# Sums and products of an RWKV scan on GpSimd instead of TensorE and VectorE, with a new order of calls

**Profile.** The page is one execution under the profiler, slowest core; times in us unless marked ns, Lnnn a source line. Parts: engine busy times, 40 slices in busy tenths (PEclk is TensorE's granted clock), DMA queues, the critical chain, the costliest instruction groups (busy, mean ns, idle before and its releaser), DMA issues. The chain is left out here.

```text
span 356.2 us, 5851 instructions; the slowest of 8 cores (347.8 to 356.2 us)
## 1 busy us (share of the span) xinstructions
PE 335.6 (94%) x2030; PEld 201.9 (57%) x2030; DVE 322.0 (90%) x460; ACT 257.5 (72%) x449; POOL 38.5 (11%) x86
## 2 busy tenths in 40 slices
PE   7999999999999999998999999889999997966995
PEld 7844899978776747864757796333233332221333
DVE  5648699999789999999899999999899997999996
ACT  1046995786677378987678792787898978865774
POOL 9102015030000100000001000000100000000031
PEclk9957999899999999999999999999999999999999
DMA  7995035429900552019601120023522010210265
GB/s 185 242 242 145 3 60 134 95 50 170 195 4 2 82 124 62 2 38 191 208 2 22 25 45 9 7 29 67 125 35 29 0 22 1 46 33 19 36 75 104
DMA packets 9429, 26.40 MB, mean 74 GB/s; under 512 B 2292, under 2 KB 2900, under 8 KB 8824
## 3 DMA queue, kind: packets, MB, share of 16 engines
q1 hardware_dynamic: 6944, 18.53, 20.8%
q0 software_dynamic: 2448, 7.47, 14.1%
q10 hardware_dynamic: 8, 0.02, 0.0%
HBM read 13.37 MB, written 5.90 MB: 54 GB/s over the span
## 5 line engine op out<-in xcount | busy, mean ns | idle before, releaser
L629 PE MATMUL bank<-w_qk,conv_a 128*128 128x192 f32 x288 | 58.0, 338 | 0.0
L629 PE MATMUL bank<-w_qk,conv_b 128*128 128x192 f32 x288 | 55.5, 330 | 0.0
L629 PEld LDWEIGHTS bank<-w_qk,conv_a 128*128 128x128 f32 x288 | 47.5, 191 | 12.0 <-issue 9.7
L629 PEld LDWEIGHTS bank<-w_qk,conv_b 128*128 128x128 f32 x288 | 49.0, 193 | 0.0
L1546 DVE SCALAR_TENSOR_TENSOR v_conv<-mix_space,vec,v_conv 96x2048 f32<-96x2048 f32 x14 | 32.8, 2344 | 0.5 <-ACT v_conv L1149 0.4
L1546 DVE SCALAR_TENSOR_TENSOR v_conv<-kv_space,vec,v_conv 96x2048 f32<-96x2048 f32 x14 | 32.7, 2338 | 0.0
L1681 DVE TENSOR_TENSOR_SCAN den<-keep_space,den,gain_space 128x512 f32<-128x512 f32 x24 | 30.7, 1278 | 2.1 <-ACT gain_space L1251 1.7
L1655 DVE TENSOR_TENSOR_SCAN top<-derived,top,bank 128x512 f32<-128x512 f32 x24 | 30.7, 1279 | 1.4 <-issue 0.7
L1705 DVE TENSOR_TENSOR_SCAN num<-keep_space,num,gain_space 128x512 f32<-128x512 f32 x24 | 30.7, 1280 | 0.6
L464 POOL DMA_DIRECT2D out_dram<-v_conv x14 | 11.3, 842 | 147.1 <-DVE v_conv L1791 147.1
L1172 ACT ACTIVATE qk_sb<-bank 128x384 f32<-128x384 f32 x32 | 15.6, 488 | 14.8 <-PE bank L629 11.5
(11 more groups left out here) (226 smaller groups left out, 667.0 us busy)
## 6 DMA issues: line engine op xcount, KB each, us to landing
xy<-x_dram SPq DMA_DIRECT2D x8, 384.0 KB, 9.2
out_dram<-v_conv POOLq DMA_DIRECT2D x14, 192.0 KB, 4.0
conv_c<-x_dram SPq DMA_DIRECT2D x12, 128.0 KB, 4.9
v_conv<-ring_space POOLq DMA_DIRECT2D x2, 768.0 KB, 9.5
out_dram<-xy SPq DMA_DIRECT2D x1, 1536.0 KB, 8.6
conv_a<-x_dram SPq DMA_DIRECT2D x8, 144.0 KB, 3.3
conv_b<-x_dram SPq DMA_DIRECT2D x8, 144.0 KB, 3.7
out_dram<-xy SPq DMA_DIRECT2D x1, 1152.0 KB, 7.1
```

The source lines that it names most:

```text
L629: ins = mm(acc, rows, weight, start=(b == 0), stop=(b == 6))
```

**Starting point.**

| | before |
|---|---|
| median of 3 runs | 352.64 us (352.25 to 358.18) |
| span of the profiled execution, slowest core | 356.2 us (cores 347.8 to 356.2) |
| PE busy | 335.6 us (94%) |
| DVE busy | 322.0 us (90%) |
| ACT busy | 257.5 us (72%) |
| POOL busy | 38.5 us (11%) |
| matmul of 128x512 f32 by a 128x128 identity (L760) | 618 ns mean |

**Reference program.**

```python
x = x + L0(_gn(x))      # group norm, 1x1 conv, depthwise 3x3, channel attention, 1x1 conv
x = x + L1(_gn(x))      # group norm, then:

k, v, r = xs @ Wk.T, xs @ Wv.T, xs @ Wr.T
def step(carry, kv_t):                       # over T = 4096 tokens, forward and backward
    p, q, o = carry
    no = max(o, u + kt); A = exp(o - no); Bw = exp(u + kt - no)
    y = (A * p + Bw * vt) / (A * q + Bw)
    no2 = max(w + o, kt); A2 = exp(w + o - no2); B2 = exp(kt - no2)
    return (A2 * p + B2 * vt, A2 * q + B2, no2), y
h = sigmoid(r) * 0.5 * (x_fwd + x_bwd)
out = (layernorm(h) * ln_g + ln_b) @ Wo.T
```

**Change tried.** GpSimd makes all 23 sums (12 of image 0, 11 of image 1) into `keep`, and all 23 products; the tail of the last step stays on VectorE. TensorE's identity matmuls for the sum are gone. `value_scan` waits for the `num` of the step before it and for an even older sum instead of the last one. Before it clears borders, GpSimd waits for its own sums and products. The calls of the four engines are put into a new order, and the second-last output chunks of image 1 wait for `y` instead of `part`.

```diff
-PE_NUMERATORS = (0, 11)
-        numer_bank = bank[0:2]
...
         def _(pool):
+            issued = {"numer": 0, "part": 0}
...
+                for name, made in issued.items():
+                    if made:
+                        pool.wait_ge(S[name], made)
...
+            def numerator(n, *steps):
+
+                for s in steps:
+                    if s:
+                        pool.wait_ge(S["numer"], count(n, "numer", s))
+                    pool.wait_ge(S["num"], count(n, "num", s + 1))
+                    pool.wait_ge(S["bonus_v"], count(n, "bonus_v", s + 1))
+                    nc.gpsimd.tensor_tensor(keep[s % SLOTS], bonus_v[s % 2][:, :], halves(num, s)[0], ALU.add).then_inc(S["numer"], 1)
+                    issued["numer"] = count(n, "numer", s + 1)
+
+            def divide(n, *steps):
+                for s in steps:
+                    p, j = divmod(s, PASS)
+                    d, a = rise[s % SLOTS], keep[s % SLOTS]
+                    pool.wait_ge(S["numer"], count(n, "numer", s + 1))
+                    pool.wait_ge(S["inverse"], count(n, "inverse", s + 1))
...
+                    nc.gpsimd.tensor_tensor(to, a, d, ALU.mult).then_inc(S["part"], 1)
+                    issued["part"] = count(n, "part", s + 1)
...
+            numerator(0, 8)
+            divide(0, 8)
+            numerator(0, 9)
+            divide(0, 9)
...
+            add_mix(0, 2)
+            numerator(1, 7)
+            divide(1, 6, 7)
+            numerator(1, 8)
+            add_mix(0, *range(3, 7))
+            divide(1, 8)
+            add_mix(0, 7)
...
         def _(pe):
...
-            def numerator(n, *steps):
-
-                for s in steps:
-                    pe.wait_ge(S["num"], count(n, "num", s + 1))
-                    pe.wait_ge(S["bonus_v"], count(n, "bonus_v", s + 1))
...
-                    acc = numer_bank[s % 2]
-                    mm(acc[:, :], ident_full, bonus_v[s % 2][:, :], start=True, stop=False)
-                    mm(acc[:, :], ident_full, halves(num, s)[0], start=False, stop=True).then_inc(S["numer"], 1)
...
                     if n and c in (6, 7):
-                        pe.wait_ge(S["part"], count(n, "part", STEPS - 1))
+                        pe.wait_ge(S["y"], count(n, "y", NC))
...
         def _(dve):
...
-                    m, e = (n, s) if s else (0, STEPS)
-                    if s or n:
+                    if s:
+                        dve.wait_ge(S["num"], count(n, "num", s))
+                    m, e = (n, s - s % 2) if s >= 2 else (0, STEPS - 1 + s)
+                    if s >= 2 or n:
                         dve.wait_ge(S["numer"], count(m, "numer", e))
...
-            def numerator(n, *steps):
-
-                for s in steps:
-                    if s:
-                        dve.wait_ge(S["numer"], count(n, "numer", s))
-                    dve.wait_ge(S["num"], count(n, "num", s + 1))
-                    dve.wait_ge(S["bonus_v"], count(n, "bonus_v", s + 1))
-                    TT(keep[s % SLOTS], bonus_v[s % 2][:, :], halves(num, s)[0], ALU.add).then_inc(S["numer"], 1)
-
-            def divide(n, *steps):
-                for s in steps:
...
-                    TT(to, numer_bank[s % 2][:, :] if s < PE_NUMERATORS[n] else a, d, ALU.mult).then_inc(S["part"], 1)
...
```

More of the change, by code:

```diff
@@ L435, in zero_borders @@
                         done += 1
+                pool.wait_ge(S["zeroed"], count(n, "zeroed", done))
             def add_taps(n, half, *taps):
@@ new lines, in divide @@
+            def divide(n, *steps):
[4 more added lines that the diff above has]
+                    pool.wait_ge(S["inverse"], count(n, "inverse", s + 1))
+                    if p == 0:
+                        to = place(forward, j)
+                        if n:
+                            pool.wait_ge(S["gated"], count(0, "gated", ORDER.index(j) + 1))
+                            pool.wait_ge(S["b2"], count(0, "b2", 16 * PASS))
+                        else:
+                            pool.wait_ge(S["v_conv"], count(0, "v_conv", HALVES * VALUE_TAPS))
+                    else:
+                        to = place(backward, s - PASS)
+                        if n:
+                            pool.wait_ge(S["mixed"], count(0, "mixed", ORDER.index(2 * PASS - 1 - (s - PASS)) + 1))
+                            pool.wait_ge(S["f2"], count(0, "f2", 16 * PASS))
+                        else:
+                            pool.wait_ge(S["v_conv"], count(1, "v_conv", HALVES * VALUE_TAPS))
+                            pool.wait_ge(S["v_sum"], count(1, "v_sum", 16 * HALVES * SIDE))
+                    nc.gpsimd.tensor_tensor(to, a, d, ALU.mult).then_inc(S["part"], 1)
+                    issued["part"] = count(n, "part", s + 1)
@@ L477, in _ @@
             zero_borders(1, 1)
+            numerator(0, 0)
+            divide(0, 0)
             zero_borders(1, 2)
+            numerator(0, 1)
+            divide(0, 1)
+            numerator(0, 2, 3)
+            divide(0, 2)
             add_taps(1, 1, 0)
+            numerator(0, 4)
+            divide(0, 3)
+            numerator(0, 5)
+            divide(0, 4)
             zero_borders(1, 3)
-            add_mix(0, *range(8))
+            divide(0, 5)
+            numerator(0, 6)
+            divide(0, 6)
+            numerator(0, 7)
+            divide(0, 7)
+            numerator(0, 8)
+            divide(0, 8)
+            numerator(0, 9)
+            divide(0, 9)
+            numerator(0, 10)
+            divide(0, 10)
+            numerator(0, 11)
+            divide(0, 11)
+            numerator(1, 0)
+            divide(1, 0)
+            numerator(1, 1)
+            divide(1, 1)
+            numerator(1, 2)
+            divide(1, 2)
+            add_mix(0, 0, 1)
+            numerator(1, *range(3, 6))
+            divide(1, 3, 4)
+            numerator(1, 6)
+            divide(1, 5)
+            add_mix(0, 2)
[5 more added lines that the diff above has]
+            add_mix(0, 7)
+            numerator(1, 9)
+            divide(1, 9)
+            numerator(1, 10)
+            divide(1, 10)
             add_mix(1, *range(6))
@@ L816, in output @@
                        start=True, stop=True).then_inc(S["o"], 1)
-            warm(*range(34))
-            tap_weights(0, 1, 2)
+            warm(*range(23))
+            tap_weights(0, 1)
+            warm(*range(23, 32))
+            tap_weights(2)
+            warm(*range(32, 35))
+            tap_weights(3, 4)
+            warm(35)
             group_deviation(0)
+            group_variance(0)
             group_mean(0)
-            group_variance(0)
-            tap_weights(3, 4)
+            qk_1x1(0)
             qk_bias()
-            qk_1x1(*range(4))
-            warm(34)
-            qk_1x1(4)
+            qk_1x1(*range(1, 7))
             value_bias(0)
-            qk_1x1(5, 6, 7)
-            value_1x1(0, *range(5))
+            qk_1x1(7)
+            value_1x1(0, 0, 1)
             out_weights()
[L832 to L835, removed]
+            value_1x1(0, *range(2, 7))
+            conv(0, *range(7))
+            gram(0, 0)
+            conv(0, 7)
             group_deviation(1)
-            gram(0, 0)
-            conv(0, 6, 7, 8)
+            value_1x1(0, 7)
             group_variance(1)
             gram(0, 1, 2)
+            conv(0, *range(8, 11))
+            value_1x1(1, 0)
             group_mean(1)
[L842 to L845, removed]
+            value_1x1(1, 1)
             value_bias(1)
-            value_1x1(1, 3)
             gram(0, 3, 4)
-            conv(0, 12, 13)
-            value_1x1(1, 4)
+            value_1x1(1, 2)
+            conv(0, 11, 12)
+            value_1x1(1, *range(3, 6))
+            conv(0, *range(13, 16))
             gram(0, 5)
[L852 to L858, removed]
+            turn(0, 16, 17)
+            gram(0, 6, 7)
+            turn(0, *range(18, 22))
+            gram(0, 8, 9)
             turn(0, 22, 23)
-            gram(0, 9, 10)
+            gram(0, 10)
             turn(0, *range(24, 28))
@@ L894, in _ @@
             keys(0, 2)
-            receptances(0, 1)
-            gram(1, 1)
+            conv(1, 8, 9)
             values(0, 2)
-            conv(1, 8)
+            keys(0, 3)
+            conv(1, 10)
+            receptances(0, 0, 1)
             values(0, 3)
[L900 to L904, removed]
             keys(0, 4)
-            conv(1, 12, 13)
+            gram(1, 4)
+            conv(1, *range(11, 14))
@@ L921, in _ @@
-            gram(1, 8)
-            keys(0, 7)
+            receptances(0, 6, 7)
+            keys(0, 6)
+            conv(1, 16, 17)
+            values(0, 6)
+            keys(0, 7)
+            conv(1, 18, 19)
+            gram(1, 7)
             values(0, 7)
-            gram(1, 9)
-            conv(1, 20)
+            conv(1, 20, 21)
+            gram(1, 8, 9)
             keys(0, 8)
-            conv(1, 21)
             values(0, 8)
@@ L930, in _ @@
             keys(0, 9)
```

(262 more changed lines are left out.)

323 lines of the change are left out of this document (121 added, 202 removed).

**Outcome.** Slower: a run takes 9.2% more time than it did.

The changed kernel takes 384.87 us (384.46 to 385.37, 4 runs), the kernel before 352.69 us beside it: 1.092 times as long, 95% interval 1.090 to 1.094, slower by 32 us. Forecast were 344 us (331 to 360) and a faster kernel.

What follows compares the result with a forecast made beforehand. The prediction took VectorE to set the pace from about 110 us on, TensorE a close second: 352.6 - 17 (saving) + 8 (contention) = 343.6, rounded to 344 us, with 331 to 360 us for 8 times in 10.

Steps and rivals of the forecast that it cites:

- strongest rival: VectorE's and GpSimd's SBUF accesses largely exclude each other, stretching scans and products beyond 23.5 us, ending near 362 us; slower: 0.23.
- a quarter of that bound: Contention at SBUF between GpSimd and VectorE: 8 us taken as likeliest, between nothing and 31 us.
- the bound: Upper limit of contention: every GpSimd operation holds VectorE about 1 us in two of three cases, 46 x 0.67 = 31 us.
- The saving of 17 us: Twelve sums and 23 products leave VectorE, nearly always busy there; some 17 us of their 23.5 us could leave the span.
- the cut from 23.5 to 17 us: Allowance for TensorE, a close second with about 322 us of work left: 17 of VectorE's 23.5 us counted, giving 336 us.
- The estimate of 0.9 to 1.4 us: Length of one GpSimd operation, from a memset's 0.47 us per 512-column stream, with two read streams beside a written one.
- 41 to 64 us in all: GpSimd's 46 operations together, said to fit into 200 us in which it is nearly idle.

**Why the prediction was wrong.**

**Main cause: GpSimd's tensor operations and VectorE's instructions with two SBUF inputs exclude each other, for a whole instruction.** With each of GpSimd's 46 sums and products replaced by five memsets, which read nothing and keep it nearly as busy (67.8 us for 81.1), and all else as in the changed kernel, the time was 353.9 us against 384.9 us, and VectorE was busy 301.9 us against 333.8 us, with about the same idle time. The stretch of 31.9 us on VectorE accounts for 31 of the 32 us of the loss. How much of a stretch reaches the time depends on the order of calls: with the order of the kernel before, 30.3 us of it cost 22.3 us (380.0 us with the reads, 357.7 us without).

The prediction named this exclusion as its strongest rival, and bounded its price at 31 us, 46 operations that hold VectorE for about 1 us in two cases of three. That is what came out, and near in both factors: 35 of VectorE's instructions were stretched beside the 46 operations, by 0.92 us in the mean, and 31.9 / 46 is 0.69 us for each operation. But it then took 8 us as likeliest, "a quarter of that bound", with no row to support the quarter. That is the step that failed first. No row of the kernel before could show the price, since GpSimd did only memsets and DMA issues there; without one, nothing spoke for the lower part of the range between nothing and the bound. Even with the bound the sum would have been 352.6 - 17 + 31 = 366.6 us, since a second step failed.

The Trainium skill, page "SBUF — State Buffer", section "SBUF: two separate sides", states that the pair of ports shared by the two engines "is an **exclusive lock**, not a bandwidth split", and names VectorE's operations with two SBUF inputs, against a GpSimd operation that reads SBUF. The traces agree: a one-column product that needs 0.15 us took 0.91 us and ended 0.01 us behind GpSimd's operation; scans with one input in PSUM stayed at 1274 ns (1279 before); with memsets on GpSimd the kept term `bonus_v` took 666 ns (665 before); with copies there, which read one tensor, it took up to 1035 ns.

**The saving of 17 us was wrong too.** The prediction took it that VectorE sets the pace from about 110 us on, so that 17 of the 23.5 us taken from it would leave the span. The work did leave: with memsets in place of the sums and products VectorE was busy 301.9 us, 20.1 us less than before. (23.5 us is the sum of the instructions' lengths, but neighbouring records overlap: one of 0.67 us is followed by the next after 0.59 us.) The time did not follow. With the memsets and the new order of calls the kernel took 353.9 us, with the memsets and the old order 357.7 us, both above the 352.7 us of before. In the first of these two the chain of work that ended last lies 73% in TensorE and 10% in VectorE, and VectorE idles 50.6 us, where core 3 of the kernel before idled 28.6 us: the 20 us came back as waits. The kernel before had VectorE at 28.42 and TensorE at 29.97 of 30 us in one stretch: with two engines so close, the cut from 23.5 to 17 us was far too small. With the old order VectorE idled 56.4 us, and TensorE, without its identity matmuls, ran from 270 to 330 us at a granted clock of 0.80 and 0.67 instead of 1.00 and 0.96. What share the clock has in that is open.

So the sum, from measured terms: 352.7 us, plus 1.2 us (the saving, the waits it turned into and the new order together), plus 31 us (exclusion), 384.9 us; the prediction had 352.6 - 17 + 8.

**GpSimd's durations.** The estimate of 0.9 to 1.4 us was right for an operation alone (1.26 us at the least) and wrong for one that meets VectorE: 1.76 us in the mean, 4.33 us at the most, as it stood behind four of VectorE's instructions. "41 to 64 us in all" came to 81.1 us.

**The new order of calls was not priced at all.** It is the smaller part: with the old order of TensorE, ScalarE and VectorE the move alone took 380.0 us, 5 us less. Two pieces of it were tried alone in the changed kernel. TensorE's old opening gave 378.5 us (6.4 us less): in the new one the matmuls of the first group norm stand behind two more tap weights and warming matmuls, and VectorE's first convolution starts at 28.96 instead of 23.01 us. VectorE's squared norms of image 1 moved ahead of one scan step gave 380.0 us (4.9 us less): with them behind it, TensorE pauses 3.96 us at 225 us, and its granted clock is then 0.50 to about 250 us. The two pieces come to more than the 5 us of the whole order; they were not run together, and the rest of the new order may gain. With memsets in place of GpSimd's sums and products the new order was the better one, 353.9 against 357.7 us.

**What to carry to other kernels.**

Before moving an elementwise operation from VectorE to GpSimd, add up VectorE's instructions with two SBUF inputs in that stretch: where they fill it, each GpSimd operation that reads SBUF can hold VectorE (here for 0.69 us for each of 46, 31.9 us against 20 us saved, and 22 to 31 us of it reached the time), while memsets left VectorE's instructions as long as before. Where the pace is shared by two engines that are both some 90% busy or more, work taken off one of them isn't a saving until a run with the work left out shows it. And a pause of TensorE may be dearer than its length: one of 3.96 us was followed here by more than 20 us at half the clock, though what that costs was not measured by itself.

**What the runs showed of the hardware.**

- A GpSimd sum or product of 128x512 f32 takes 1.26 us at the least, a copy 0.61 us, a memset 0.52 us; on VectorE the sum takes 0.68 us.
- The exclusion works on the smallest instruction: one column on VectorE waited 0.76 us for GpSimd.
- The wait is counted inside the instruction's duration on both engines, so it appears as busy time, not as idle time or as a wait: VectorE looked 87% busy after the change with 20 us less work.
- What such a stretch costs is not a fixed share of it: 31.9 us moved the time by 31 us in the new order of calls, 30.3 us by 22.3 us in the old one. With copies on GpSimd 8.3 us of stretch came with about 1 us of time, but GpSimd also had less to do there.
